# Nearest-neighbour search by chunk maxima, with the chosen chunks gathered back from DRAM

**Trace summary.** How to read it: one execution, slowest core, us unless ns; L and a number is a source line. 1 busy time by engine, 2 the same in 40 slices (tenths; PEclk the granted TensorE clock), 3 DMA queues, 4 the chain that set the end, 5 groups by cost and what they waited for, 6 DMA issues and landing times.

```text
span 1724.5 us, 17864 instructions
## 1 busy us (share of the span) xinstructions
PE 1536.3 (89%) x5992; PEld 1092.8 (63%) x5992; DVE 1292.1 (75%) x1319; ACT 734.3 (43%) x564; POOL 195.7 (11%) x205
## 2 busy tenths in 40 slices
PE   0388989979878878699999999999999999999997
PEld 0244446757666665456657788887777777667785
DVE  6777626749999999737668788578876888876776
ACT  0000004624434343512323667567664766554453
POOL 0000000000000000578883000000000000000000
PEclk9988989989999999899999999999999999999999
DMA  9968767730000001699979999799978999789992
GB/s 384 411 219 337 280 232 252 286 145 1 12 25 12 24 12 60 237 393 367 363 279 370 370 370 368 270 384 360 366 290 330 363 357 360 264 335 352 366 385 89
DMA packets 76127, 460.44 MB, mean 267 GB/s; under 512 B 10032, under 2 KB 15152, under 8 KB 25392
## 3 DMA queue, kind: packets, MB, share of 16 engines
q1 hardware_dynamic: 57024, 415.26, 62.6%
q10 hardware_dynamic: 14960, 36.18, 5.5%
q0 software_dynamic: 4096, 8.40, 1.5%
HBM read 436.73 MB, written 10.49 MB: 259 GB/s over the span
## 4 chain that ended last, share of the span: by engine, by line
PE 58%; DVE 22%; issue 8%; ACT 3%; DMA 1%; ACTq 0%; DVEq 0%
PE ps L1098 22%; PE ps L1089 11%; PE ps L1104 11%; DVE top_v L1008 8%; PE ps L1123 6%; DVE top_i L1010 4%; DVE low L693 2%; PE ps L1051 2%; PE ps L1132 1%; ACT high L420 1%; PE ps L1070 1%; DVE t L720 1%; PE ps L1045 1%; PE ps L1063 1%; DVE low L688 1%
## 5 line engine op out<-in xcount | busy, mean ns | idle before, releaser
L693 DVE TENSOR_TENSOR low<-raw,high 128x2048 fp32r<-128x2048 f32 x227 | 510.7, 2288 | 145.8 <-ACT high L420 142.8
L420 ACT ACTIVATE high<-raw 128x2048 fp32r<-128x2048 f32 x227 | 426.8, 1910 | 132.4 <-PE ps L1104 65.4
L1098 PE MATMUL ps<-high,xh 128*128 128x512 f32 x972 | 313.0, 403 | 20.2 <-ACT high L420 19.6
L1098 PE MATMUL ps<-high,xl 128*128 128x512 f32 x972 | 301.0, 391 | 0.0
L1089 PE MATMUL ps<-raw,xh 128*128 128x512 f32 x616 | 270.3, 592 | 1.6 <-ACT scores L629 1.6
L1104 PE MATMUL ps<-low,xh 128*128 128x512 f32 x972 | 261.9, 392 | 5.5 <-DVE low L693 5.5
L1098 PEld LDWEIGHTS ps<-high,xh 128*128 128x128 f32 x972 | 181.3, 189 | 70.0 <-ACT high L420 22.9
L1104 PEld LDWEIGHTS ps<-low,xh 128*128 128x128 f32 x972 | 182.5, 188 | 47.0 <-DVE low L693 9.3
L1098 PEld LDWEIGHTS ps<-high,xl 128*128 128x128 f32 x972 | 183.1, 188 | 38.7
L1089 PEld LDWEIGHTS ps<-raw,xh 128*128 128x128 f32 x616 | 116.2, 190 | 133.9 <-issue 129.9
L629 ACT ACTIVATE scores<-ps 128x1024 f32<-128x1024 f32 x128 | 122.2, 1028 | 143.3 <-DVE top_i L1010 102.2
(11 more groups left out here) (168 smaller groups left out, 1136.9 us busy)
## 6 DMA issues: line engine op xcount, KB each, us to landing
raw<-at SPq DMA_DIRECT2D x396, 1024.0 KB, 5.9
xh<-t ACTq DMA_DIRECT2D x24, 512.0 KB, 4.3
xr<-x_in ACTq DMA_DIRECT2D x12, 512.0 KB, 5.9
x_after<-t ACTq DMA_DIRECT2D x12, 512.0 KB, 6.2
xr<-x_after ACTq DMA_DIRECT2D x12, 512.0 KB, 6.9
scaled_rows<-t ACTq DMA_DIRECT2D x4, 512.0 KB, 3.3
gathered<-scaled_rows,near_i POOLq DMA_INDIRECT x128, 5.5
out<-t ACTq DMA_DIRECT2D x4, 512.0 KB, 6.2
```

The lines of the kernel that those rows point to most:

```text
L420: act.activation(high[:, q % HI], raw[:, slot_of(s, q)], ACT.Copy).then_inc(hi_ready, 1)
L693: TT(low[:, slot], raw[:, slot], high[:, q % HI].bitcast(F32), ALU.subtract).then_inc(lo_ready, 1)
L1098: mm(acc(p, i * BANK, BANK), x_part[:, at_tile + j, :], chunk(high[:, q % HI, j], i), start=(q, j) == (0, 0) and x_part is xh[b], stop=False)
```

**Old kernel.**

- median of 3 runs: 1722.62 us (1719.43 to 1725.8)
- the profiled execution: its own time: 1726.31 us
- its span in the profile: 1724.5 us
- TensorE busy: 1536.3 us (89%)
- VectorE busy: 1292.1 us (75%)
- ScalarE busy: 734.3 us (43%)
- GpSimd busy: 195.7 us (11%)
- DMA moved: 460.44 MB, mean 267 GB/s

**Task.**

```python
def _L0_gnn_ref(x, A, W1, b1, W2, b2, sigma, k):
    z = _lap_mul(A, x) @ W1 + b1
    z = jax.nn.leaky_relu(z, negative_slope=0.1)
    sq = jnp.sum(z * z, axis=-1)
    d2 = sq[:, None] + sq[None, :] - 2.0 * (z @ z.T)
    d2 = jnp.maximum(d2, 0.0)
    S = jnp.sqrt(d2 + 1e-10)
    S = jnp.exp(-S / (2.0 * sigma))
    order = jnp.argsort(-S, axis=-1)
    ranks = jnp.argsort(order, axis=-1)
    S = jnp.where(ranks < k, S, 0.0)
    A2 = S + A
    out = _lap_mul(A2, x) @ W2 + b2
    return out

x = _layernorm(x + _L0_gnn_ref(x, adj, L0_gnn_W1, L0_gnn_b1, L0_gnn_W2, L0_gnn_b2, 1, 4), axis=-1)
x = _layernorm(x + _L1_gnn_ref(x, adj, L1_gnn_W1, L1_gnn_b1, L1_gnn_W2, L1_gnn_b2), axis=-1)
x = _layernorm(x + _L2_gnn_ref(x, adj, L2_gnn_W), axis=-1)
x = _layernorm(x + _L3_gnn_ref(x, adj, L3_gnn_weight), axis=-1)
```

**Modification.** Each tile of scores is now also stored to DRAM (2 MB, by the sync engine's queue). VectorE reduces the 4096 scores of a row to the maxima of 64 chunks of 64, takes the four chunks with the largest maxima by `max` and `max_index` over the 64, and adds the row's base. GpSimd gathers these four chunks of each row from DRAM by four indirect DMAs a tile into `cands`, and VectorE runs `max` and `max_index` over these 256. The final scan of a tile comes after the chunk pick two tiles later, its gathers after the casts three tiles later. The NEAR steps map the positions back with a few small operations. In KNN's first panel the pieces 0 to 5 are multiplied whole in place of 0, 1, 4 and 5, and the split of piece 6 waits until the last scores are reduced and stored. The loops over the tiles on ScalarE, VectorE and GpSimd are unrolled; TensorE's code is unchanged but for the whole pieces.

```diff
 WHOLE_LATE = (0, 1, 8, 15, 22)
 SPLIT = [m for m in range(len(SMOOTHED)) if m >= len(EARLY) and m - len(EARLY) not in WHOLE_LATE]
+CHUNKS = 64
+CHUNK = N // CHUNKS
+CANDS = 2
+TILES = N // P
+FIRST_SPLIT = 6
 WHOLE = {KNN: tuple(range(9)), GCN1: (), GCN2: (4, 5, 8, 11), HYPER: (4, 5, 8, 11), NORMED: (6, 7, 8)}
-WHOLE_FIRST = {KNN: (0, 1, 4, 5), GCN1: (8, 9, 10, 11), GCN2: (), HYPER: (4, 5, 8, 10),
+WHOLE_FIRST = {KNN: tuple(range(FIRST_SPLIT)), GCN1: (8, 9, 10, 11), GCN2: (), HYPER: (4, 5, 8, 10),
                NORMED: (4, 5, 9, 10, 11)}
...
                 sp.wait_ge(raw_free, n + 1)
                 sp.dma_start(raw[:, n % RAW, :, :], at[p, q]).then_inc(loaded[n % RAW], 16)
+            def store_scores():
+                for tile in range(TILES):
+                    sp.wait_ge(flag("scores_out"), 4 + 4 * (tile + 1))
+                    sp.dma_start(score_rows[tile].rearrange("(p c) d -> p (c d)", p=P),
+                                 scores[tile % 2][:, :]).then_inc(scores_stored[tile % 2], 16)
             def stream(s, p, t):
                 if not kept(s, p, t):
+                    if s == KNN and is_first(p) and t == RAW:
+                        store_scores()
                     n, lies = p * PIECES + (consumed(s, 0, t) - RAW), place(s, p)
                     if not is_first(p):
                         n, lies = sp.snap(n), sp.snap(lies)
...
                                base=0, pattern=[[-1, P]], channel_multiplier=1).then_inc(consts_up, 1)
             pool.tensor_copy(ones_r[:, :], ones[:, :]).then_inc(consts_up, 1)
             pool.sem_inc(flag("staging_free"), 2)
+            pool.iota(row_base[:, :], pattern=[[0, 1]], base=0, channel_multiplier=CHUNKS)\
+                .then_inc(consts_up, 1)
             pool.sem_inc(g_used, TOP)
             pool.wait_ge(flag("z_low"), PANELS)
-            with pool.Fori(0, PANELS) as p:
-                for k in range(KT):
-                    pool.wait_ge(flag("staging_free"), KT * p + k + 1)
-                    for src, dst in ((zh, z_tile_h), (zl, z_tile_l)):
-                        pool.tensor_copy(dst[k % 2][:, :], src[:, bass.ds(p * PW + k * P, P)].bitcast(F32))\
-                            .then_inc(flag("staged"), 1)
+            def fetch_chunks(tile):
+                at_buffer = tile % CANDS
+                pool.wait_ge(flag("chunks_picked"), tile + 1)
+                pool.wait_ge(scores_stored[tile % 2], 16 * (tile // 2 + 1))
+                if tile >= CANDS:
+                    pool.wait_ge(flag("found"), tile - CANDS + 1)
+                for n in range(TOP):
+                    pool.indirect_dma_start(
+                        out=cands[:, at_buffer, n * CHUNK:(n + 1) * CHUNK], out_offset=None, in_=score_rows[tile][:, :],
+                        in_offset=bass.IndirectOffsetOnAxis(ap=chunk_row[:, at_buffer, n:n + 1], axis=0),
+                    ).then_inc(cands_in[at_buffer], 16)
+            for tile in range(TILES):
+                pool.wait_ge(flag("staging_free"), tile + 1)
+                for src, dst in ((zh, z_tile_h), (zl, z_tile_l)):
+                    pool.tensor_copy(dst[tile % 2][:, :], src[:, tile * P:(tile + 1) * P].bitcast(F32))\
+                        .then_inc(flag("staged"), 1)
+                if tile >= 3:
+                    fetch_chunks(tile - 3)
+            for tile in range(TILES - 3, TILES):
+                fetch_chunks(tile)
             pool.wait_ge(consts_in, 16 * 11)
...
             def high_part(s, p, q):
                 act.wait_ge(loaded[slot_of(s, q)], slot_use(s, p, q))
-                if s == KNN and isinstance(p, int) and q < HI:
-                    act.wait_ge(flag("searched"), 2 + N // P - (q < HI // 2))
+                if s == KNN and is_first(p) and q == FIRST_SPLIT:
+                    act.wait_ge(flag("chunks_reduced"), TILES)
+                    for stored_of in scores_stored:
+                        act.wait_ge(stored_of, 16 * TILES // 2)
                 act.wait_ge(raw_free, consumed(s, p, q) - HI)
                 act.activation(high[:, q % HI], raw[:, slot_of(s, q)], ACT.Copy).then_inc(hi_ready, 1)
...
             for q in range(PIECES):
                 finish(SMOOTH, 0, q)
-            def scores_out(p, q):
-                k = q // 2
-                if q % 2 == 0:
-                    act.wait_ge(flag("searched"), KT * p + k + 1)
-                for r in range(2):
-                    pair = q % 2 * 2 + r
-                    act.wait_ge(flag("scores_up"), 4 * (KT * p + k) + pair + 1)
-                    act.activation(scores[k % 2][:, pair * PW:(pair + 1) * PW], ps[:, pair * PW:(pair + 1) * PW],
+            for tile in range(TILES):
+                p, k = tile // KT, tile % KT
+                if tile >= 2:
+                    act.wait_ge(flag("chunks_reduced"), tile - 1)
+                    act.wait_ge(scores_stored[tile % 2], 16 * (tile // 2))
+                for pair in range(4):
+                    act.wait_ge(flag("scores_up"), 4 * tile + pair + 1)
+                    act.activation(scores[tile % 2][:, pair * PW:(pair + 1) * PW], ps[:, pair * PW:(pair + 1) * PW],
                                    ACT.Copy).then_inc(flag("scores_out"), 1)
-            for q in range(PIECES):
-                scores_out(0, q)
-            with act.Fori(1, PANELS) as p:
-                for q in range(PIECES):
-                    scores_out(p, q)
-                    finish(NEAR, p - 1, q)
+                if p > 0:
+                    for step in {0: (0,), 3: (1,), 5: (4,), 7: (7,)}.get(k, ()):
+                        finish(NEAR, p - 1, step)
             panel(KNN, 0, NEAR, 3)
             with act.Fori(1, PANELS) as p:
...
         @block.vector
         def _(dve):
             TT, TS, STT = dve.tensor_tensor, dve.tensor_scalar, dve.scalar_tensor_tensor
-            near = Chain(dve, "near_dve", 3)
+            near = Chain(dve, "near_dve", 2 + 2 + TOP + 2 + 1 + 1)
             picks = Chain(dve, "picks_dve", TOP * KT)
             ln = {s: Chain(dve, f"norm_dve{s}", n) for s, n in
                   ((KNN, 2 + 2 * KT + 1), (GCN2, 2 * KT + 1), (HYPER, 2 * KT + 1), (NORMED, 2 + 2 * KT + 1))}
             mob = Chain(dve, "mobius_dve", 17)
             hyp = Chain(dve, "hyper_dve", 23)
-            dve.sem_inc(flag("searched"), 2)
             dve.sem_inc(acc_free, 2)
             for which in (xr_used, *(flag(n) for n in ("normed_acc", "sums_read", "gcn1_t2"))):
                 dve.sem_inc(which, 1)
...
                     if q == 0:
                         near.begin(p)
                         dve.wait_ge(flag("sq_col_up"), PANELS)
+                        dve.wait_ge(flag("found"), KT * (p + 1))
                         near.link(STT(dist[:, :, :], top_v[:, :, 0:TOP], -2.0, bc(part(sq_col, place(s, p), KT), TOP),
                                       ALU.mult, ALU.add))
                         TS(dist[:, :, :], dist[:, :, :], 0.0, TINY, ALU.max, ALU.add).then_inc(flag("near_d2"), 1)
-                        near.link(dve.tensor_copy(tiles(near_i, place(s, p)), top_i[:, :, 0:TOP]))
+                        near.link(TS(near_in[:, :, :], top_at[:, :, 0:TOP], CHUNK - 1, None, ALU.bitwise_and),
+                                  TS(near_of[:, :, :], top_at[:, :, 0:TOP], CHUNK.bit_length() - 1, None,
+                                     ALU.logical_shift_right))
+                        near.link(*[STT(near_c[:, n], near_of[:, :, :], float(n), bc(chunk_i[:, p % 2, :, n], TOP),
+                                        ALU.is_equal, ALU.mult) for n in range(TOP)])
+                        near.link(TT(near_c[:, 0], near_c[:, 0], near_c[:, 1], ALU.add),
+                                  TT(near_c[:, 2], near_c[:, 2], near_c[:, 3], ALU.add))
+                        near.link(TT(near_c[:, 0], near_c[:, 0], near_c[:, 2], ALU.add))
+                        near.link(STT(tiles(near_i, place(s, p)), near_c[:, 0], float(CHUNK), near_in[:, :, :],
+                                      ALU.mult, ALU.add))
                     if q == 3:
                         dve.wait_ge(flag("near_s_up"), p + 1)
                         near.link(dve.tensor_reduce(out=c[:, 1, :], in_=tiles(near_s, place(s, p)), op=ALU.add, axis=AX.X))
...
             for q in range(PIECES):
                 finish(SMOOTH, 0, q)
-            def search(p, k):
-                wait_apart(dve, flag("scores_out"), 4 + 4 * (KT * p + k + 1))
-                dve.max(out=top_v[:, k, :], in_=scores[k % 2][:, :]).then_inc(flag("maxima"), 1)
-                wait_apart(dve, flag("maxima"), KT * p + k + 1)
-                dve.max_index(out=top_i[:, k, :], in_max=top_v[:, k, :], in_values=scores[k % 2][:, :])\
-                   .then_inc(flag("searched"), 1)
-            for k in range(KT):
-                search(0, k)
-            with dve.Fori(1, PANELS) as p:
-                dve.wait_ge(flag("searched"), 2 + KT * p)
-                finish(NEAR, p - 1, 0)
-                for k in range(KT):
```

(55 more changed lines are left out.)

**Outcome.** The edit saved 3.5% of the run time.

The changed kernel takes 1661.83 us (median of 4 runs, 1658.49 to 1663.20) against 1722.22 us for the kernel before in the same comparison: ratio 0.9645, 95% interval 0.9622 to 0.9669, 60 us less. The span of the profiled execution is 1661.4 us (before 1724.5).

The account below looks back on a forecast made before the run. TensorE, with GpSimd close behind, was to bound the search at 7.9 us a tile; 59 us gained up to piece 6 less about 4 given back takes 1722.6 - 55 = 1668 us, range 1640 to 1702 in 8 cases of 10.

Parts of the forecast that it names:

- 59 us gained up to piece 6: KNN's first panel: piece 6 starts near 660 us (629 + 31) against 718.85 before, 59 us gained.
- VectorE sets the pace of the search, and TensorE will set the new one: Search: VectorE's two scans make a tile 9.7 us; TensorE's 32 matmuls need 7.46 us and set the new pace.
- The reduction costs what a scan of that width costs, and the small scans 2 us, 6.4 us in all: VectorE, per search tile: reduction over 4096 at 4.43 us, scans of 64 and 256 with waits 2 us; 6.4 us.
- A tile takes 7.9 us, with GpSimd close behind TensorE: Search: TensorE at 7.46 us, GpSimd at 7 us, set 7.5 to 8.2 us a tile; 7.9 taken.
- The forecast's strongest rival: Search: gathers of 2.4 us make a tile 11.4 us and the kernel 1777 us; slower at all was given 0.09.
- The store may take 13 us, and two buffers hide about that: Search: the 2 MB store of a tile's scores is bounded by 13 us, about what two buffers hide.
- The border takes some 30 us in series, six whole pieces cover 21: After the search's last matmul: eviction, store, gathers, final scan, NEAR steps take some 30 us; six whole pieces cover 21.
- The late neighbour gathers give back about 4 us: KNN: neighbour gathers start later against TensorE and may give back about 4 us of the 59 gained.
- The whole pieces: KNN's first panel: six whole pieces at 3.5 us each cover 21 us of the border's some 30.

**Why the prediction was right.**

The main cause of the 60 us is that VectorE scans the 4096 scores of a row once in place of twice, so that TensorE and no longer VectorE paces the search. With one long scan put back into the changed kernel, and all else of the change kept, a tile takes 10.44 us in place of 7.47 and the kernel 1770 us (one run) in place of 1662, where the kernel before takes 1725. The forecast was 1668 us, from 59 us gained up to piece 6 (the split piece behind the six whole ones) less 4 us given back by the neighbour gathers. Its steps, one by one:

- **VectorE sets the pace of the search, and TensorE will set the new one.** Right. From the search's first matmul to KNN's first piece it was 307.0 us before and is 241.8 now: 9.6 and 7.6 us a tile. TensorE is busy for 40.00 of 40 us there, and with a quarter of its matmuls in the search left out these 241.8 us become 208.6.
- **The reduction costs what a scan of that width costs, and the small scans 2 us, 6.4 us in all.** Right: 4.42 us for the reduction, 6.1 us for VectorE's whole tile. The reduction saves nothing by itself; the saving is that positions are sought among 64 and 256 values instead of 4096.
- **A tile takes 7.9 us, with GpSimd close behind TensorE.** The term that was mis-sized: a tile takes 7.47 us, TensorE's own time. GpSimd had been summed to 7.0 us, already below that, so the 0.4 us on top rested on no row. GpSimd needs less still: its gathers were priced at 1.31 us, the mean of the neighbour gathers, 33 of the 128 of which start while a split runs on VectorE; in the search a gather takes 0.95 us, with 0.30 us between two, so that four of them and 0.6 us of casts come to an estimated 5.6 us a tile. The 0.43 us between 7.9 and 7.47 make 13 us over 31 tiles. The forecast's strongest rival, gathers of 2.4 us each and a kernel of 1777 us, did not come about: no gather of the search took more than 1.13 us.
- **The store may take 13 us, and two buffers hide about that.** Only a bound, and far off: 2 MB land in 6.8 us. The Trainium skill, page "DMA: Bandwidth & Descriptors", section "Anatomy of one DMA", puts a DMA at about 2.0 us plus its bytes at 436 GB/s, by which 2 MB would take an estimated 6.8 us; the trace agrees, though the page's fit is for DMAs issued by GpSimd and this store is issued by the sync engine. With TensorE's work in the search cut by a quarter the kernel became 28 us faster, so neither store nor gathers held the search back.
- **The border takes some 30 us in series, six whole pieces cover 21.** Right: 28 us from the first whole piece, 614.4, to the split piece 6, 642.0; the six pieces took 20.9.
- **The late neighbour gathers give back about 4 us.** Right in kind, too small: 13.7 us. Piece 6 was 74.4 us ahead, and 65.4 were left at the product that needs the first panel's neighbours, where TensorE waits 7.5 us. That product then ran in 3.78 us in place of 1.95: between 702.7 and 706.6 us, after the idle stretch, the granted clock was 0.50, TensorE's lower level (1.2 GHz). At the end 60.7 us were left; 1.9 us of what was lost is an idle stretch of TensorE whose cause is not known. With half of these gathers left out the wait is gone and the kernel is 12 us faster.
- **The whole pieces.** Their set was counted as part of the gain, but the start of the gathers limits what they bring. The old set put back cost nothing that can be told (ratio to the kernel before 0.9636 against 0.9645), and in the kernel before the new set alone brought 6 us (3 to 9) of the 14 by which its split pieces could start earlier, TensorE now waiting 8.3 us for the picks.

The two misses lie on opposite sides: up to piece 6 the kernel gained 74.4 us where 59 were forecast, 15 better, nearly all of it in the search; after it 10 us more were given back. That they offset each other is luck, and by it the forecast of 1668 us stands nearer to 1661.8 us than its parts.

**What to carry to other kernels.**

Where one engine passes twice over a wide row to find a few extremes, one reduction to block maxima and a search among the few blocks that can hold them takes away a whole pass, and a trip through DRAM for these blocks can hide behind the engine that becomes the new pace, as it did here for all tiles but the last, whose trip stood in series at the border (28 us, of which the whole pieces covered 21). Price the new limit from rows taken beside the same work on other engines: the mean issue time of a gather was 1.31 us in one stage and 0.95 us in another here. And where a stage ends earlier, ask which chain starts only at its end; here pulling TensorE's work forward at the border was paid back as a wait, and only a shorter chain of gathers was seen to move the end.

**What was not expected of the hardware.**

GpSimd's issue of one indirect gather takes 0.94 us while VectorE reduces or is idle, and 1.9 to 3.0 us where it starts while one of VectorE's splits runs, a subtraction of two operands in SBUF. The last of these splits in the first panel of the changed kernel, and the timeline of GpSimd around it:

```profile
662.40 2.29 DVE L730 TENSOR_TENSOR low<-raw,high 128x2048 fp32r<-128x2048 f32 x1 [0.43 <-ACT high L465]
```

```profile
660.85 1.95 POOL L433 DMA_INDIRECT gathered<-scaled_rows,near_i  x1 [0.30 <-issue]
663.10 2.42 POOL L433 DMA_INDIRECT gathered<-scaled_rows,near_i  x1 [0.30 <-issue]
665.82 0.94 POOL L433 DMA_INDIRECT gathered<-scaled_rows,near_i  x1 [0.30 <-issue]
```

The gather is not slowed but held: the split ends at 664.69 us and the gather that started inside it at 665.52, 0.83 us later. All 30 gathers of this trace that start inside a split end 0.81 to 0.83 us after that split, however early they started; the two that start just before one take 0.94 us. Of the gathers that start inside VectorE's chunk reduction, 110 in all, none takes more than 0.96 us.

The Trainium skill, page "SBUF — State Buffer", section "Who interferes with whom", states that a VectorE instruction with two SBUF inputs contends with a GpSimd instruction that reads SBUF, and that a reduction on trn2 never does. The trace agrees with the second, and with the first as far as a gather, which reads its row numbers from SBUF, is such an instruction. The same section reports a probe in which such a two-input instruction did not stall DMAs; here it held up the issue of the gathers, and the measurement decides. That the gathers end with the splits is what the times show; by what means the one holds the other is not shown, and no run here took the splits away alone. Nine of the first panel's 32 gathers fall into that stretch, and at about 1.1 us more each (2.37 us from one to the next, 21.35/9, against 1.25) they lengthen the chain that TensorE waits for by an estimated 10 us.
